# A fused attention and expert-layer kernel on one core: VectorE turns the gelu's result into a token-contiguous array for the down router

## The chip, the cores and the metric

The kernel runs on one core of a Trainium2 chip. Its metric is device microseconds for one execution, all eight batches included. Engines are named as the profile names them: PE (TensorE matmul), PEld (its weight load, which overlaps PE), DVE (VectorE), ACT (ScalarE), POOL (GpSimd, unused after setup) and SP (SyncE, which issues the DMAs).

## What is computed

`x` is 8 batches of 1024 tokens by 128 channels, in float32. The reference is a layer of attention and a layer of experts, each with a norm before and after it and a residual:

```
x = x + layernorm(attn(layernorm(x)))        # 2 heads of 64; layernorm, q/k rmsnorm, softmax, Wo
x = x + layernorm(ffn(layernorm(x)))         # on rows of 1024 = 8 tokens x 128 channels

def kmoe(x_flat, W_router, A, B, scale, bias, d_in1, d_in2, ...):
    logits = x_flat @ W_router.T             # 64 experts
    vals, idx = top_k(logits, 2);  probs = softmax(vals)
    xs = x_flat.reshape(-1, d_in1, d_in2)
    Y = einsum('nkoi,nij,nkpj->nkop', A[idx], xs, B[idx])
    return einsum('nkop,nk->nop', Y, probs).reshape(...) * scale + bias

h = kmoe(x, W_up, A_up, B_up, ...)           # 32x32 -> 64x64 per row
h = gelu(h)
y = kmoe(h, W_down, A_down, B_down, ...)     # 64x64 -> 32x32 per row
```

A batch has 128 such rows (called tokens in the expert layer). The down router's logits are a product of the 4096 values of `h` of each row with `W_down`: a matmul that contracts over all 64 x 64 positions.

## The kernel before, in words

Everything of a batch stays in SBUF. One list of steps, `STEADY`, is a *turn*; `PROGRAM` runs it ten times, and a step written `name.i/a` works in turn `b` on batch `b+a`. So one turn holds the expert layer of batch b, the attention (scores, values, output projection) of batch b+1, the norm, qkv and first scores of batch b+2 and the end of batch b-1. Each engine walks through the same list and does its own part of each step, in that order and no other: **the list is the instruction order of every engine**, and semaphores join them. A wait of one step holds back all later steps of that engine.

Small matmul results go through a `ring` of four PSUM banks. A step that opens a bank waits until the bank's occupant four fills before was emptied (by DVE, "D", or ACT, "A"). `scores` and `values` have banks of their own (`bank0` to `bank3`).

The steps that matter here, with their lines in the profile of before:

- `stage2.0` to `.3` (PE L730): the up layer's second product, 64 x 64 tiles into two ring banks each. DVE adds the bias into `tok` (L562), two instructions a step.
- `gelu.0` to `.3` (ACT L374): gelu in place on a quarter of `tok` each, 1024 elements a partition. `hid` is a view of `tok`: partition = half and column index, free = 64 groups g by 64 positions p, with p contiguous.
- `dlogits.0` to `.7` (PE L742): the down router. For each position p and half h the stationary operand (the weights that are loaded) is `hid[64h.., :, p]`, 64 groups that lie 64 float32 apart (256 bytes), and the moving operand `wdn[64h.., p, :]`. The 128 products of a batch (two instructions each in the trace) accumulate in two banks. It waits for `gelu_ready` of all four gelus.
- `top2.1` (DVE L436 to L448): logits out, the two best experts, their one-hot rows. `route.1` (PE L677) transposes those and waits for them (`hot_ready`).
- `end.1` (DVE L428 to L431) and `rms.0` (DVE L506 to L511): small vector chains of other batches that stand between the stage2 additions and `top2.1` on DVE.
- `dstage1` (PE L756, DVE L567) and `dstage2` (PE L773): the down products. `wo` (PE L657), `norm_y`, `norm2`, `norm1`, `end.0` (DVE L420 and on) lie between them and the next turn's `route.0`.
- `qkv.6`, `.7` (PE L615, ACT L313 and L301, DVE L502) stand between stage2.1 and stage2.2; `oT`, `kT`, `qT` (PE L651, L624) are transposes in the same ring; `scores` is PE L635 with ACT L328, `values` PE L644.

Of the kernel before, what the change touches and what calls it, by code (L numbers as in the profile page):

```python
# [57 lines left out]
for _word in """  # L58
values.1/1 values.2/1 norm1.0/2 norm1.1/2 values.3/1 dstage2.4/-1 scores.3/1 dstage2.5/-1 scores.4/1 dstage2.6/-1 norm2.2
norm2.3 scores.5/1 dstage2.7/-1 values.4/1 values.5/1 values.6/1 values.7/1 xt.0 xt.1 scores.6/1 values.8/1 logits.0 end.0/-1  # L60
top2.0 scores.7/1 xq.0 values.9/1 route.0 xq.1 prob.0 norm1.2/2 values.10/1 values.11/1 norm1.3/2 values.12/1 gather_b.0
gather_b.1 gather_b.2 gather_b.3 values.13/1 values.14/1 values.15/1 scores.8/1 gather_b.4 gather_b.5 xnT.0/2 gather_b.6
scores.9/1 values.16/1 values.17/1 spread.0 gather_b.7 gather_a.0 scores.10/1 gather_a.1 stage1.0 gather_a.2 qkv.0/2 qkv.1/2
values.18/1 gather_a.3 xnT.1/2 stage1.1 gather_a.4 qkv.2/2 qkv.3/2 gather_a.5 values.19/1 stage1.2 qkv.4/2 gather_a.6 gather_a.7
scores.11/1 stage1.3 qkv.5/2 scores.12/1 stage2.0 stage2.1 gelu.0 qkv.6/2 qkv.7/2 values.20/1 stage2.2 stage2.3 end.1/-1 gelu.1
rms.0/2 gelu.2 gelu.3 scores.13/1 values.21/1 values.22/1 values.23/1 dlogits.0 dlogits.1 dlogits.2 dlogits.3 scores.14/1
end.2/-1 dlogits.4 dlogits.5 dlogits.6 dlogits.7 scores.15/1 oT.0/1 top2.1 kT.0/2 route.1 kT.1/2 values.24/1 values.25/1
values.26/1 dgather_a.0 prob.1 dgather_a.1 dgather_b.0 dgather_b.1 values.27/1 dgather_b.2 dgather_a.2 dgather_a.3 dgather_a.4
values.28/1 dgather_a.5 dgather_a.6 values.29/1 dgather_b.3 dgather_b.4 dgather_b.5 values.30/1 dgather_b.6 dgather_a.7
dgather_b.7 values.31/1 spread.1 dstage1.0 dstage1.1 wo.0/1 oT.1/1 dstage1.2 dstage1.3 qT.0/2 end.3/-1 qT.1/2 wo.1/1 dstage2.0  # L70
norm_y.0/1 scores.0/2 norm_y.1/1 dstage2.1 scores.1/2 norm_y.2/1 dstage2.2 values.0/2 end.4/-1 dstage2.3 norm_y.3/1 scores.2/2
norm_y.4/1 norm2.0/1 norm2.1/1
""".split():
# [751 lines left out]
```

## Time and profile before

| | |
|---|---|
| time, median of 3 runs | 890.55 us (887.78 to 893.08) |
| the profiled execution | 890.63 us, of which its span 888.9 us |
| PE busy | 763.1 us (86%), 20896 matmul instructions |
| DVE busy | 654.2 us (74%) |
| ACT busy | 461.7 us (52%) |
| mean granted TensorE clock | 0.948 |
| one turn in the middle | 96.3 to 96.7 us |

Read it so: seven of the eight expert layers run in turns that are full of attention work, and the eighth runs nearly alone at the end. A share over the whole span mixes the two. The busy share of an engine says little by itself; what counts in a turn is which engine waits for which, and the program's list fixes what can fill a wait.

### The profile page before, as it was taken

What the parts mean: (1) busy time and instruction counts of PE and PEld (TensorE: products, weight loads), DVE (VectorE), ACT (ScalarE), POOL (GpSimd) and SP (SyncE); (2) the same over time, 40 slices, a digit from 0 to 9 for tenths busy, and PEclk for the clock granted to TensorE, in tenths of its full rate; (3) what the DMA queues carried; (4) which work ended last, traced back from release to release, by engine and by line L of the source; (5) the groups of instructions that cost most, each with busy time, mean ns of one, the idle gap of its engine ahead of it and who ended that gap; (6) DMA issues with size and microseconds to landing.
All of it is one profiled execution on the core that took longest, in us unless ns stands there. A gap on an engine that the chain in (4) does not pass through costs nothing.

```text
span 888.9 us, 45434 instructions
## 1 busy us (share of the span) xinstructions
PE 763.1 (86%) x20896; PEld 560.9 (63%) x20896; DVE 654.2 (74%) x1889; ACT 461.7 (52%) x905; POOL 0.2 (0%) x4
## 2 busy tenths in 40 slices
PE   3799898989999999989999999999798998857661
PEld 1356465866688657856677657866486657744661
DVE  3877696579968888579858986889657793878453
ACT  4475755537564756457554747475554635340321
POOL 0000000000000000000000000000000000000000
PEclk9799999999999999999999999999999999957875
DMA  9500000000000100010000000010000000000000
GB/s 226 180 2 1 26 2 4 3 8 23 4 4 4 51 3 5 3 52 3 5 3 26 29 3 4 4 52 3 3 4 27 4 4 4 4 26 3 4 27 24
DMA packets 4862, 19.22 MB, mean 22 GB/s; under 512 B 1089, under 2 KB 1601, under 8 KB 4033
## 3 DMA queue, kind: packets, MB, share of 16 engines
q1 hardware_dynamic: 4672, 16.32, 5.9%
q8 instruction: 164, 2.69, 1.3%
q14 instruction: 26, 0.20, 0.1%
HBM read 12.13 MB, written 4.19 MB: 18 GB/s over the span
## 4 chain that ended last, share of the span: by engine, by line
PE 67%; DVE 19%; issue 7%; ACT 5%; DMA 0%; ACTq 0%; DVEq 0%
PE bank L635 13%; PE bank L644 12%; PE ring L742 9%; PE ring L716 6%; PE ring L615 5%; PE ring L756 3%; PE ring L730 3%; DVE bn L420 3%; PE ring L601 3%; PE ring L773 3%; PE ring L597 3%; PE ring L657 2%; ACT y L366 1%; DVE mv L423 1%; PE ring L624 1%
## 5 line engine op out<-in xcount | busy, mean ns | idle before, releaser
L328 ACT ACTIVATE pT<-bank,shift,k_scale 128x512 f32<-128x512 f32 x256 | 185.2, 774 | 144.0 <-PE bank L635 142.9
L635 PE MATMUL bank<-qT,kT 64*128 64x512 f32 x512 | 166.7, 656 | 9.9 <-ACT pT L328 8.9
L644 PEld LDWEIGHTS bank<-vv,pT 128*64 128x64 f32 x4096 | 132.0, 138 | 55.4 <-issue 53.2
L644 PE MATMUL bank<-vv,pT 128*64 128x65 f32 x4096 | 149.9, 225 | 2.1 <-issue 1.0
L742 PEld LDWEIGHTS ring<-wdn,tok 64*64 64x64 f32 x2048 | 76.1, 246 | 8.8 <-issue 5.3
L742 PE MATMUL ring<-wdn,tok 64*64 64x64 f32 x2048 | 78.1, 309 | 2.8 <-ACT tok L374 2.7
L773 PEld LDWEIGHTS ring<-ga,tok 64*32 64x32 f32 x4096 | 45.9, 115 | 52.7 <-issue 51.1
L635 PEld LDWEIGHTS bank<-qT,kT 64*128 64x128 f32 x512 | 49.1, 188 | 45.1 <-ACT pT L328 28.9
L773 PE MATMUL ring<-ga,tok 64*32 64x32 f32 x4096 | 54.2, 204 | 25.3 <-issue 23.9
L716 PE MATMUL ring<-gb,xq 32*32 32x64 f32 x4096 | 55.9, 239 | 14.0 <-issue 10.5
L716 PEld LDWEIGHTS ring<-gb,xq 32*32 32x32 f32 x4096 | 50.1, 143 | 27.0 <-issue 18.1
L555 DVE STREAM_TRANSPOSE ga<-ring 128x512 f32<-128x512 f32 x64 | 66.1, 1078 | 0.0
L555 DVE STREAM_TRANSPOSE gb<-ring 128x512 f32<-128x512 f32 x64 | 61.0, 1052 | 0.5
L313 ACT ACTIVATE sq<-ring 128x256 f32<-128x256 f32 x64 | 25.2, 394 | 64.7 <-PE ring L615 64.5
L562 DVE TENSOR_TENSOR tok<-ring,bup 128x512 f32<-128x512 f32 x64 | 40.4, 684 | 21.7 <-PE ring L730 21.4
L558 DVE TENSOR_TENSOR gb<-ring,pb_up 128x512 f32<-128x512 f32 x64 | 41.2, 686 | 20.2 <-PE ring L716 18.8
L615 PE MATMUL ring<-wqkv,xnT 128*128 128x384 f32 x128 | 53.2, 534 | 0.9 <-ACT xnT L306 0.9
L374 ACT ACTIVATE tok<-tok 128x1024 f32<-128x1024 f32 x32 | 34.1, 1065 | 37.3 <-DVE tok L562 36.5
L436 DVE COPY lg<-ring 128x64 f32<-128x64 f32 x16 | 3.6, 225 | 65.9 <-PE ring L742 56.9
L567 DVE TENSOR_TENSOR tok<-ring,pb_dn 128x512 f32<-128x512 f32 x64 | 40.7, 685 | 9.4 <-PE ring L756 8.4
L730 PE MATMUL ring<-gb,ga 64*64 64x64 f32 x2048 | 36.8, 221 | 11.0 <-issue 9.8
L756 PE MATMUL ring<-gb,tok 64*64 64x64 f32 x2048 | 38.8, 221 | 8.1 <-issue 5.5
(120 smaller groups left out, 1084.8 us busy)
## 6 DMA issues: line engine op xcount, KB each, us to landing
xin<-in_x SPq DMA_DIRECT2D x8, 512.0 KB, 3.4
out<-ydn SPq DMA_DIRECT2D x8, 512.0 KB, 2.8
wdn<-in_w_down SPq DMA_DIRECT2D x1, 2048.0 KB, 22.9
gb<-in_a_up SPq DMA_DIRECT2D x2, 512.0 KB, 9.3
gb<-in_b_up SPq DMA_DIRECT2D x2, 512.0 KB, 12.7
ga<-in_a_down SPq DMA_DIRECT2D x2, 512.0 KB, 15.9
ga<-in_b_down SPq DMA_DIRECT2D x2, 512.0 KB, 19.2
bdn<-in_bias_down SPq DMA_DIRECT2D x1, 512.0 KB, 23.4
```

What stands on the lines that cost most here:

```text
L328: A.activation(pT[:, n % RING, :], banks[h][:, :], ACT.Exp, bias=shift[:, 0:1], scale=k_scale[b % 2][:, i % T, h:h + 1]).then_inc(S["probs ...
L555: V.transpose(to, filled(step, b, i).rearrange("q (p j) -> q p j", j=D1)).then_inc(S["ring_by_D"], 1)
L558: V.tensor_tensor(up_t[:, 8 * i:8 * i + 8, half, :], filled(step, b, 2 * i + half).rearrange("q (g p) -> q g p", g=8), pb_up[:, half, 8 * ...
L567: V.tensor_tensor(hid[:, g:g + 8, :].rearrange("q g (k o) -> q g k o", k=2), filled(step, b, 2 * i + half).rearrange("q (g k o) -> q g k o ...
L615: M(begin(step, b, i)[:, 0:3 * C], xnT[:, i * P:(i + 1) * P], wqkv[:, :], start=True, stop=True).then_inc(S["ring_filled"], 1)
L635: M(banks[h][:, :], kT[DH * h:DH * h + DH, kt * P:(kt + 1) * P], qT[DH * h:DH * h + DH, qh * BANK:(qh + 1) * BANK], start=True, stop=True) ...
L644: last = M(banks[2 + h][G * j:G * j + G, VW * q:VW * q + VW], pT[:, i % RING, P * q + G * j:P * q + G * j + G], vv[b % 2][:, kt, h, :], st ...
L716: last = M(pair[c % 2][to:to + Q, F1 * r:F1 * r + F1], xq[Q * c:Q * c + Q, :, 8 * i + r], up_b[Q * c:Q * c + Q, 8 * i + r, k, :], start=Tr ...
L730: last = M(pair[half][to:to + G, F1 * r:F1 * r + F1], up_a[G * h:G * h + G, half, 8 * i + r, :], up_t[G * h:G * h + G, 8 * i + r, half, :] ...
L742: last = M(ring_bank(step, b, p % 2)[to:to + G, 0:E], hid[G * h:G * h + G, :, p], wdn[G * h:G * h + G, p, :], start=(p < 2), stop=(p >= F1 ...
L756: last = M(pair[half][to:to + G, F1 * r:F1 * r + F1], hid[G * h:G * h + G, g, :], dn_a[G * h:G * h + G, g, :], start=True, stop=True)
L773: last = M(bank[Q * q:Q * q + Q, t % 16 * D1:t % 16 * D1 + D1], hid[G * h:G * h + G, g, k * D1:(k + 1) * D1], dn_b[G * h:G * h + G, turned ...
```

## The change

A new array `tokT` holds the gelu's result with the 64 groups side by side for each position. Four new steps `turn.0` to `.3`, one DVE copy each (128 partitions, 1024 elements), read `hid` with the groups 256 bytes apart and write runs of 8 floats. `dlogits` takes its stationary operand from `tokT`, where the 64 groups are contiguous, and waits for the turns (`hid_turned`) and no longer for the gelus. The matmuls are otherwise the same, in number, shape and order. Lines of the changed kernel are one to five higher from there on: L562 is L563, L742 is L747, L677 is L682.

```
-values.1/1 values.2/1 norm1.0/2 norm1.1/2 values.3/1 dstage2.4/-1 scores.3/1 dstage2.5/-1 scores.4/1 dstage2.6/-1 norm2.2
+dstage2.3/-1 scores.3/1 dstage2.4/-1 scores.4/1 dstage2.5/-1 norm2.1 values.3/1 values.4/1 norm1.0/2 norm1.1/2 norm2.2 norm2.3
...
         tok = sb("tok", [P, G * F1])
+        tokT = sb("tokT", [P, F1, G])
...
-                 "spread_ready", "gelu_ready", "out_ready", "out_stored", "dve_chain"]
+                 "spread_ready", "gelu_ready", "hid_turned", "out_ready", "out_stored", "dve_chain"]
...
+                elif step == "turn":
+                    dve.wait_ge(S["gelu_ready"], 4 * b + i + 1)
+                    V.tensor_copy(tokT.rearrange("q p (s g) -> q p s g", s=2)[:, :, :, 8 * i:8 * i + 8],
+                                  hid.rearrange("q (s g) p -> q p s g", s=2)[:, :, :, 8 * i:8 * i + 8]).then_inc(S["hid_turned"], 1)
...
                 elif step == "dlogits":
                     if i == 0:
-                        pe.wait_ge(S["gelu_ready"], 4 * (b + 1))
+                        pe.wait_ge(S["hid_turned"], 4 * (b + 1))
...
-                            last = M(ring_bank(step, b, p % 2)[to:to + G, 0:E], hid[G * h:G * h + G, :, p], wdn[G * h:G * h + G, p, :],
+                            last = M(ring_bank(step, b, p % 2)[to:to + G, 0:E], tokT[G * h:G * h + G, p, :], wdn[G * h:G * h + G, p, :],
```

The list of steps is written anew. Three places of it matter below. In the rows, a name before the arrow is written and those behind it are read, and x64 counts matmuls of one kind in a row.

PE, from the last qkv steps to `route.1`, before (ring<-gb,ga is stage2, bank<-vv,pT values in eights, bank<-qT,kT scores in twos, ring<-wdn,tok dlogits, ring<-cst,y the oT and ring<-cst,qk the kT transposes, ring<-cst,oh route.1):

```order
L615 MATMUL ring<-wqkv,xnT 128x384 x2
L644 MATMUL bank<-vv,pT 64x65 x8
L730 MATMUL ring<-gb,ga 64x64 x64
L635 MATMUL bank<-qT,kT 128x512 x2
L644 MATMUL bank<-vv,pT 64x65 x24
L742 MATMUL ring<-wdn,tok 64x64 x64
L635 MATMUL bank<-qT,kT 128x512 x2
L742 MATMUL ring<-wdn,tok 64x64 x64
L635 MATMUL bank<-qT,kT 128x512 x2
L651 MATMUL ring<-cst,y 128x128 x4
L624 MATMUL ring<-cst,qk 128x128 x4
L677 MATMUL ring<-cst,oh 128x128 x2
```

and in the change:

```order
L620 MATMUL ring<-wqkv,xnT 128x384 x2
L735 MATMUL ring<-gb,ga 64x64 x64
L656 MATMUL ring<-cst,y 128x128 x4
L649 MATMUL bank<-vv,pT 64x65 x56
L640 MATMUL bank<-qT,kT 128x512 x2
L747 MATMUL ring<-wdn,tokT 64x64 x64
L640 MATMUL bank<-qT,kT 128x512 x2
L747 MATMUL ring<-wdn,tokT 64x64 x64
L640 MATMUL bank<-qT,kT 128x512 x2
L629 MATMUL ring<-cst,qk 128x128 x8
L682 MATMUL ring<-cst,oh 128x128 x2
```

The values step that stood between qkv.7 and stage2.2 is gone from there; seven values steps and the oT transposes, instead of three values steps, stand between stage2.3 and dlogits; and both kT transposes now stand ahead of route.1.

DVE, the same place, before (tok<-ring,bup are the stage2 additions, ssq the qkv sums; the last two rows are the first of `end.1`):

```order
L562 TENSOR_TENSOR tok<-ring,bup 128x512 x4
L502 TENSOR_REDUCE ssq<-sq 128x4 x2
L562 TENSOR_TENSOR tok<-ring,bup 128x512 x4
L428 TENSOR_SCALAR rv<-mv 128x8
L411 TENSOR_SCALAR rs<-rv 128x8
```

and in the change:

```order
L563 TENSOR_TENSOR tok<-ring,bup 128x512 x4
L567 COPY tokT<-tok 128x128x8
L503 TENSOR_REDUCE ssq<-sq 128x4 x2
L563 TENSOR_TENSOR tok<-ring,bup 128x512 x4
L567 COPY tokT<-tok 128x128x8 x3
L429 TENSOR_SCALAR rv<-mv 128x8
```

One turn stands ahead of the qkv sums and three behind the last addition; `end.1`, `rms.0` and `top2.1` follow on DVE as before.

DVE, from the first dstage1 evacuation (tok<-ring,pb_dn) to the first norm of the attention output (bn<-y), before (y<-ring,bo_rows is wo, xnT<-ring is oT.1, qT<-ring is qT.1):

```order
L567 TENSOR_TENSOR tok<-ring,pb_dn 128x512 x4
L528 TENSOR_TENSOR y<-ring,bo_rows 128x512
L526 COPY xnT<-ring 128x512
L567 TENSOR_TENSOR tok<-ring,pb_dn 128x512 x4
L517 COPY qT<-ring 128x512
L528 TENSOR_TENSOR y<-ring,bo_rows 128x512
L420 BN_STATS bn<-y 128x6 x8
```

and in the change:

```order
L518 COPY qT<-ring 128x512
L527 COPY xnT<-ring 128x512
L572 TENSOR_TENSOR tok<-ring,pb_dn 128x512 x4
L529 TENSOR_TENSOR y<-ring,bo_rows 128x512 x2
L421 BN_STATS bn<-y 128x6 x8
L424 BN_AGGR mv<-bn 128x2 x8
L572 TENSOR_TENSOR tok<-ring,pb_dn 128x512 x4
```

The qT and oT copies moved ahead of dstage1, and the norm's statistics ahead of the second half of dstage1's evacuations.

## Rows read from the trace of the kernel before

**Rows 1.** Stretch view of one turn: PE, PEld, DVE, ACT, POOL busy; PE clock; DMA.

```profile
546.70:643.00 96.30, 88.69 (x2521) 65.88 (x2520) 74.48 (x221) 54.91 (x111) 0.00 (x0) 1.00 0.04 15
```

**Rows 2.** Waits of PE in that turn: us in total, times, longest.

```profile
PE ring L716 <- issue: 3.7, 2, 2.1
PE ring L677 <- DVE oh L448: 1.1, 1, 1.1
```

**Rows 3.** Groups by line and shape, whole span: busy, mean ns; idle before, releaser.

```profile
L742 PE MATMUL ring<-wdn,tok 64*64 64x64 f32 x2048 | 78.1, 309 | 2.8 <-ACT tok L374 2.7
L742 PEld LDWEIGHTS ring<-wdn,tok 64*64 64x64 f32 x2048 | 76.1, 246 | 8.8 <-issue 5.3
...
L756 PE MATMUL ring<-gb,tok 64*64 64x64 f32 x2048 | 38.8, 221 | 8.1 <-issue 5.5
...
L730 PE MATMUL ring<-gb,ga 64*64 64x64 f32 x2048 | 36.8, 221 | 11.0 <-issue 9.8
...
L730 PEld LDWEIGHTS ring<-gb,ga 64*64 64x64 f32 x2048 | 33.2, 135 | 18.5 <-issue 12.0 <-DVE gb L558 5.3 <-DVE tok L562 0.6
```

**Rows 4.** Weight loads of 32 columns: L716 128 bytes apart, L773 contiguous.

```profile
L716 PEld LDWEIGHTS ring<-gb,xq 32*32 32x32 f32 x4096 | 50.1, 143 | 27.0 <-issue 18.1
...
L773 PEld LDWEIGHTS ring<-ga,tok 64*32 64x32 f32 x4096 | 45.9, 115 | 52.7 <-issue 51.1
```

**Rows 5.** Timeline of PE, stage2 to route.1: start, us, what, idle before.

```profile
537.18 2.10 PE L730 MATMUL ring<-gb,ga 64*64 64x64 f32 x128
539.21 1.56 PE L615 MATMUL ring<-wqkv,xnT 128*128 128x384 f32 x4
...
542.73 1.16 PE L730 MATMUL ring<-gb,ga 64*64 64x64 f32 x64 [0.22 <-ACT vv L301]
...
546.66 4.92 PE L742 MATMUL ring<-wdn,tok 64*64 64x64 f32 x128
...
557.38 1.13 PE L635 MATMUL bank<-qT,kT 64*128 64x512 f32 x4
...
559.66 0.44 PE L677 MATMUL ring<-cst,oh 128*128 128x128 f32 x2
559.94 0.60 PE L624 MATMUL ring<-cst,qk 128*128 128x128 f32 x4
560.47 1.62 PE L644 MATMUL bank<-vv,pT 128*64 128x65 f32 x48
```

**Rows 6.** Timelines of DVE and of ACT in the same stretch.

```profile
538.38 2.48 DVE L562 TENSOR_TENSOR tok<-ring,bup 128x512 f32<-128x512 f32 x4 [1.25 <-PE ring L730]
...
542.51 2.69 DVE L562 TENSOR_TENSOR tok<-ring,bup 128x512 f32<-128x512 f32 x4
...
557.48 0.23 DVE L436 COPY lg<-ring 128x64 f32<-128x64 f32 x1 [6.28 <-PE ring L742]
...
540.10 1.06 ACT L374 ACTIVATE tok<-tok 128x1024 f32<-128x1024 f32 x1
```

**Rows 7.** DVE groups nearest to a turn copy, and the qkv sums, whole span.

```profile
L502 DVE TENSOR_REDUCE ssq<-sq 128x4 f32<-128x256 f32 x64 | 24.9, 407 | 18.3 <-ACT sq L313 17.5
...
L481 DVE STREAM_TRANSPOSE ydn<-ring 128x1024 f32<-128x1024 f32 x8 | 15.7, 1965 | 18.0 <-PE ring L773 18.0
...
L484 DVE TENSOR_TENSOR ydn<-ydn,bdn 128x1024 f32<-128x1024 f32 x8 | 9.8, 1225 | 0.3
...
L404 DVE TENSOR_SCALAR ga<-ga,bits 128x2048 f32<-128x2048 f32 x2 | 2.6, 1286 | 0.1
```

**Rows 8.** Timelines of PE and DVE in the last batch's expert layer.

```profile
829.42 9.54 PE L742 MATMUL ring<-wdn,tok 64*64 64x64 f32 x256 [2.66 <-ACT tok L374]
...
825.79 2.48 DVE L562 TENSOR_TENSOR tok<-ring,bup 128x512 f32<-128x512 f32 x4 [1.30 <-PE ring L730]
```

**Rows 9.** Timelines, the turn before: first dstage1 evacuation on DVE, route.0 on PE.

```profile
473.15 2.56 DVE L567 TENSOR_TENSOR tok<-ring,pb_dn 128x512 f32<-128x512 f32 x4
...
507.38 0.44 PE L677 MATMUL ring<-cst,oh 128*128 128x128 f32 x2 [0.19 <-DVE oh L448]
```

More of the change, by code:

```diff
@@ L58 @@
 for _word in """
-values.1/1 values.2/1 norm1.0/2 norm1.1/2 values.3/1 dstage2.4/-1 scores.3/1 dstage2.5/-1 scores.4/1 dstage2.6/-1 norm2.2
-norm2.3 scores.5/1 dstage2.7/-1 values.4/1 values.5/1 values.6/1 values.7/1 xt.0 xt.1 scores.6/1 values.8/1 logits.0 end.0/-1
-top2.0 scores.7/1 xq.0 values.9/1 route.0 xq.1 prob.0 norm1.2/2 values.10/1 values.11/1 norm1.3/2 values.12/1 gather_b.0
-gather_b.1 gather_b.2 gather_b.3 values.13/1 values.14/1 values.15/1 scores.8/1 gather_b.4 gather_b.5 xnT.0/2 gather_b.6
@@ L63 @@
[L63 to L71, printed above, removed]
@@ L72 @@
-norm_y.4/1 norm2.0/1 norm2.1/1
+dstage2.3/-1 scores.3/1 dstage2.4/-1 scores.4/1 dstage2.5/-1 norm2.1 values.3/1 values.4/1 norm1.0/2 norm1.1/2 norm2.2 norm2.3
+values.5/1 scores.5/1 dstage2.6/-1 dstage2.7/-1 xt.0 xt.1 end.0/-1 scores.6/1 values.6/1 values.7/1 logits.0 scores.7/1
+values.8/1 values.9/1 top2.0 xq.0 route.0 scores.8/1 prob.0 xq.1 gather_b.0 gather_b.1 gather_b.2 gather_b.3 norm1.2/2 norm1.3/2
+values.10/1 values.11/1 values.12/1 values.13/1 spread.0 gather_b.4 scores.9/1 gather_b.5 xnT.0/2 gather_b.6 gather_b.7
@@ new lines @@
+values.14/1 values.15/1 xnT.1/2 qkv.0/2 qkv.1/2 gather_a.0 scores.10/1 stage1.0 gather_a.1 qkv.2/2 qkv.3/2 qkv.4/2 stage1.1
+values.16/1 gather_a.2 gather_a.3 gather_a.4 scores.11/1 stage1.2 gather_a.5 qkv.5/2 values.17/1 gather_a.6 gather_a.7 stage1.3
+scores.12/1 stage2.0 gelu.0 stage2.1 turn.0 qkv.6/2 qkv.7/2 gelu.1 stage2.2 stage2.3 gelu.2 oT.0/1 values.18/1 values.19/1
+gelu.3 values.20/1 turn.1 values.21/1 values.22/1 values.23/1 values.24/1 turn.2 turn.3 scores.13/1 end.1/-1 dlogits.0 rms.0/2
@@ new lines @@
+dlogits.1 dlogits.2 dlogits.3 end.2/-1 scores.14/1 dlogits.4 dlogits.5 dlogits.6 dlogits.7 scores.15/1 top2.1 kT.0/2 kT.1/2
+route.1 values.25/1 prob.1 values.26/1 values.27/1 dgather_b.0 dgather_b.1 dgather_b.2 dgather_b.3 values.28/1 dgather_a.0
+dgather_a.1 dgather_b.4 dgather_b.5 values.29/1 dgather_a.2 dgather_a.3 dgather_a.4 dgather_a.5 values.30/1 dgather_b.6
+values.31/1 dgather_a.6 dgather_a.7 dgather_b.7 qT.0/2 spread.1 qT.1/2 oT.1/1 dstage1.0 dstage1.1 wo.0/1 wo.1/1 norm_y.0/1
+dstage1.2 scores.0/2 dstage1.3 end.3/-1 values.0/2 values.1/2 scores.1/2 norm_y.1/1 dstage2.0 norm_y.2/1 dstage2.1 end.4/-1
@@ L73 @@
+norm_y.3/1 scores.2/2 dstage2.2 norm_y.4/1 norm2.0/1 values.2/2
 """.split():
```

## The prediction, made before the run

> **What bounds the kernel now.** I read one turn in the middle first, since seven of the eight expert layers run in such turns. The stretch view gives 96.3 us with PE busy for 88.7 and DVE for 74.5, the clock granted in full [rows 1]. The view of waits then says what PE's remaining time is: the largest wait that names another engine is 1.1 us, and the rest is mostly "issue", in which nothing that the profile shows holds it [rows 2]. So in a turn PE waits for almost nobody: **PE's own work sets the turn**, and time taken out of PE is worth its face value as long as no other engine then comes late. The engine to watch is DVE: it waits 6.28 us for the end of `dlogits` in front of `top2.1` [rows 6], which is most of the room it has in this part of the turn.
>
> The groups show why `dlogits` is a target. L742, L730 and L756 are the same matmul by shape and count (64x64 by 64x64, 2048 instructions), but L742 holds PE for 78.1 us and the two others for 36.8 and 38.8; its weight load takes 246 ns and that of L730 135 [rows 3]. What differs is the address step of the weights: 256 bytes from column to column in L742, 4 in the others. A second pair points the same way: at 32 columns a step of 128 bytes takes 143 ns (L716) and a step of 4 takes 115 (L773) [rows 4].
>
> A page's rule speaks against the change here. The Trainium skill, page "TensorE: Matmul & The Clock Gate", section "LDWEIGHTS (loading the stationary operand)", has the load last P/1.2 ns with P the number of columns and no term for their step; for 64 columns that is an estimate of 53 ns before and after, and nothing would be gained on PE. The trace has two durations for 64 columns and disagrees. The page "Advanced Engine Details and Errata", section "SBUF Cachelines", has a penalty wherever each access meets another 16-byte line, with which the two pairs of rows agree.
>
> **PE's part.** A `dlogits` of one batch runs from 546.66 to 557.38 with one scores step inside. A scores step is 1.13 us (its row at 557.38), so `dlogits` itself is 10.72 - 1.13 = 9.6 us. At the pace of stage2, 128 instructions from 537.18 to 539.21, i.e. 2.03 us, its 256 would take 4.06 us [rows 5]. I take this pace because stage2 uses the same four 64x64 corners of the array in the same rotation. The accumulation over p is no reason for less that I can see in the rows; values accumulates too. To it comes what stage2 pays and `dlogits` so far does not: 9.8 us of "issue" over eight batches for L730 and 5.5 for L756 [rows 3], so 0.7 to 1.2 us a batch where many short matmuls follow each other. I take 0.9. PE thus gets back 9.6 - 5.0 = 4.6 us a batch.
>
> **The price of a turn copy.** No row shows DVE reading SBUF with a wide step. The lower bound is L404, one contiguous source, 2048 elements in 1286 ns: half of it is 0.65 us. The upper is L481, 1024 elements with a step on both sides, 1.97 us. Between them lies L484, 1024 elements at about one a cycle, 1.23 us [rows 7]. I take 1.23, since the writes are runs of 8 and only the reads are spread, and keep both ends.
>
> By the section on cachelines named above each element of the copy meets a line of its own, which would push the price to the upper end; what the change saves on PE would then come back on DVE, and the sum would be that of the dear turn below (886) in place of 863. No row here shows it.
>
> **The stretch from stage2.0 to route.1,** with 537.18 as zero. Before: stage2.3 starts at 5.55, after ACT has freed qkv.7's bank; `dlogits` ends at 20.20; route.1 starts at 22.48 [rows 5]. The change brings three more values steps (0.54 each, a third of 1.62) and one more transpose step (kT.1, 0.53) into it, so the same content costs 24.6 before.
>
> In the change ACT's order up to there stays, so stage2.3 again runs from 5.55 to 6.7. PE then has oT.0 (0.53), seven values (3.78) and a scores step (1.13) and could start `dlogits` at 12.1. DVE: the first four additions end at 3.68; gelu.0 ends at 3.98 (540.10 + 1.06) [rows 6]; turn.0 to 5.2; two qkv sums of 0.41 [rows 7] to 6.0; four additions, 2.48, to 8.5. gelu.3 on ACT needs the last of these and ends near 9.6, hidden by turn.1 and turn.2; the three turns end at 12.2. So **PE waits 0.1 us** for the new array, because the seven values steps cover it. Without that cover it would be 5.5 us. Then both go on: PE has `dlogits` 4.06 + 0.9 and a scores step, to 18.3; DVE has `end.1` and `rms.0`, which before ran from 545.20 to 551.20 (when it began to wait) [rows 6], 6.0 us, to 18.2. From there to route.1 DVE needs 2.28 as before (557.38 to 559.66), and PE has scores.15 and both kT (2.2) meanwhile. route.1 starts at 20.6. **The saving is 24.6 - 20.6 = 4.0 us a turn**, and DVE's 6 us of waiting are used up.
>
> Queues: SP and POOL are not touched. What is queued behind a turn on DVE is the next addition or `end.1`; ACT waits for these only through gelu and the norm's second half, and both have slack here.
>
> **The other moves.** The norm's statistics stand ahead of half of dstage1's evacuations. From dstage1's first evacuation to route.0 DVE took 34.2 us, and PE waited 0.19 us at the end of it [rows 9] (1.1 in the next turn [rows 2]). The change takes two copies of 512 out of DVE there (2 x 0.62, a quarter of 2.48) and three transpose steps out of PE (3 x 0.53): DVE comes 0.3 us later against PE. I charge 0.3 a turn. The dgather steps alternate between DVE and ACT as before, with one values step less; I cost them at nothing, since PE's own work covers them, and the step that left is 0.54 us of cover; gone, it would cost that a turn.
>
> **The last batch** has no values to hide behind. DVE's additions end at 828.27, three turns at 1.23 end at 831.96, where `dlogits` began at 829.42 [rows 8]: 2.5 us later. `dlogits` is 9.54 - 4.06 - 0.9 to 2 shorter. Net 1.5 us gained.
>
> **The sum,** against the profiled execution's 890.6 us (the median of the runs shown is 890.55): 7 x 4.0 + 1.5 - 7 x 0.3 = 27.4. That is **863 us**.
>
> **Rivals.**
> *A cheap turn.* At 0.65 the turns end at 10.3 and `rms.0` at 16.3, so PE is never late: route.1 at 19.4 without issue idle to 20.3 with it, 4.3 to 5.2 saved a turn; the last batch starts 0.6 later and gains 3.4. 7 x 4.7 + 3.4 - 2.1 = 34, so 856; with no issue idle 852. For it: DVE's contiguous row. Against it: the wide step. 0.21.
> *A dear turn.* At 1.97 turn.0 ends at 5.95, the additions at 9.25, the turns at 15.2, `rms.0` at 21.2 and route.1 starts at 23.5: PE waits 3.1 us at `dlogits`, and 1.1 is saved a turn. The last batch loses 0.8. 7.7 - 0.8 - 2.1 = 4.8, so 886. DVE becomes the bound. 0.16.
> *The other moves cost 2 us a turn and not 0.3,* because DVE without its 6 us of room comes late at route.0 or dstage2.0: 7 x 1.7 = 12 more, 875. For it: PE already waits up to 1.1 at route.0. Against it: the DVE chain there is the same work, less two copies. 0.12.
> *The weights' step is not what makes L742 slow* (the accumulation, say), the change doesn't do what it says, and `dlogits` stays at 9.6. Then it ends at 12.2 + 9.6 + 1.1 = 22.9 and route.1 starts at 25.2 against 24.6: 0.6 a turn lost, 0.3 for the other moves, 2.5 in the last batch: 7 x 0.9 + 2.5 = 9, so 899, slower. It decides from about 8.7 us a `dlogits` upwards. The two pairs of rows speak against it. 0.05.
> The rule on LDWEIGHTS named above would give this last time.
>
> **How the numbers follow.** The forecast, 857 to 870, has 0.46. The range reaches over the cheap turn (without its best end) and the dear one without its far end: 850 to 885. It leaves out the slower case, about 0.03 below and 0.08 of the dear turn above. A measurement of this kernel tells about 0.5% from no change, 886.1 to 895.1. Faster: forecast, cheap turn, other moves and most of the dear turn, 0.88; same: the rest of the dear turn and some of the last rival, 0.07; slower: 0.05.
>
> **What would show it.** L747's weight load near 135 ns and its PE time near 36 to 40 us show the first step right; 246 ns shows the last rival. The mean of the copy L567 chooses among the three prices. DVE's wait in front of `top2.1` should fall from 6.3 us to under 1; a wait of PE at L747 for `tokT` above 1 us a turn means that the turns are late, and waits of PE at L682 or L778 above 1.5 us that DVE now sets the turn. A turn of 92 to 93 us fits the sum. I would be wrong on the size if PE's "issue" idle grew all over the turn, since faster matmuls use instructions up faster, or if PE lost its clock in a new wait.

## The result, and the profile after

The changed kernel takes **874.85 us** (median; 873.06 to 883.35) beside 890.9 us for the kernel before, measured with it: ratio 0.9861, 95% interval 0.9828 to 0.9893 (the two medians alone give 0.982). Two later comparisons, on two chips, gave 877.25 us beside 896.78, ratio 0.9783 (0.9715 to 0.9851), and 872.78 us beside 890.64, 0.9785 (0.9736 to 0.9835). So it is 1.4 to 2.2% faster; the forecast was 3.1%. The time lies in the range of 850 to 885 us but not in the forecast of 857 to 870, and by the medians 16, 20 and 18 us of the 27.4 arrived. As the kernel before differs by up to 0.8% from chip to chip, times from different chips are best compared by their ratios to it.

The profiled execution took 875.47 us, 15.2 less than that of before; its span is 873.7 us, with a mean granted clock of 0.921. PE's part of the page, and the queue that brings its instructions (see below):

```profile
PE 728.8 (83%) x20896; PEld 523.3 (60%) x20896; DVE 680.3 (78%) x1921; ACT 459.7 (53%) x905; POOL 0.2 (0%) x4
...
q8 instruction: 164, 2.69, 1.3%
```

PE is busy for 34.3 us less (763.1 before), which is more than the span fell by; the clock was 0.948 before. The groups of the down router and its neighbours, whole span (busy, mean ns; idle before, releaser), answer to [rows 3, 4]:

```profile
L747 PE MATMUL ring<-wdn,tokT 64*64 64x64 f32 x2048 | 36.5, 228 | 5.1 <-DVE tokT L567 4.4 <-issue 0.7
L747 PEld LDWEIGHTS ring<-wdn,tokT 64*64 64x64 f32 x2048 | 34.1, 142 | 16.3 <-issue 8.5 <-DVE tokT L567 7.6
...
L778 PE MATMUL ring<-ga,tok 64*32 64x32 f32 x4096 | 54.5, 209 | 34.1 <-issue 27.9 <-DVE tok L572 5.9
L649 PE MATMUL bank<-vv,pT 128*64 128x65 f32 x4096 | 150.5, 227 | 9.5 <-issue 7.3
L567 DVE COPY tokT<-tok 128x1024 f32<-128x1024 f32 x32 | 33.0, 1075 | 0.0
```

The weight load of `dlogits` went from 246 to 142 ns and its hold on PE from 78.1 to 36.5 us, 41.6 us in all. A turn copy takes 1.08 us. In the list of waits the array is waited for once, in the last batch:

```profile
PE ring L778 <- DVE tok L572: 5.9, 5, 3.8
PE ring L747 <- DVE tokT L567: 4.4, 1, 4.4
```

The stretch in which I had worked out the saving is that of [rows 5, 6]; here are the same places of the changed kernel, PE first and DVE behind it:

```profile
530.66 2.54 PE L735 MATMUL ring<-gb,ga 64*64 64x64 f32 x128
...
542.59 2.37 PE L747 MATMUL ring<-wdn,tokT 64*64 64x64 f32 x128
...
546.58 2.14 PE L747 MATMUL ring<-wdn,tokT 64*64 64x64 f32 x128
...
550.93 0.44 PE L682 MATMUL ring<-cst,oh 128*128 128x128 f32 x2
```

```profile
534.67 1.08 DVE L567 COPY tokT<-tok 128x1024 f32<-128x1024 f32 x1
...
538.72 3.08 DVE L567 COPY tokT<-tok 128x1024 f32<-128x1024 f32 x3
...
548.75 0.23 DVE L437 COPY lg<-ring 128x64 f32<-128x64 f32 x1 [0.96 <-PE ring L747]
```

From stage2.0 to route.1 it takes 550.93 - 530.66 = 20.27 us, where I had 20.6; DVE's wait fell from 6.28 to 0.96. So the stretch went as forecast, and the loss must be in the rest of the turn.

The turn that I had taken from the kernel before is not a whole one: [rows 1] begins with a `dlogits` and ends at 643.00, in the middle of stage2; the next `dlogits` starts at 647.85. The whole turn (columns as in [rows 1]):

```profile
546.66:647.85 101.19, 92.07 (x2615) 68.37 (x2612) 77.57 (x231) 57.17 (x114) 0.00 (x0) 1.00 0.04 14
```

It has 7.2 us of issue idle. So "one turn in the middle" of 96.3 us and the sign "a turn of 92 to 93 us" compare with the wrong base; the sum doesn't use them. The first six turns before take 94.7 to 101.2 us, 97.8 in the mean, and 3.7 less would have been 94.1.

These are the means over the first six turns (start of one `dlogits` to that of the next, from the starts in the trace; the third column is experiment e3 below, the new list without the array). The rest is what lies between `route.1` and the next stage2.0:

| us a turn | before | after | new list, old `dlogits` |
|---|---|---|---|
| whole turn | 97.8 | 95.5 | 100.7 |
| stage2.0 to route.1 | 23.3 | 21.1 | 25.4 |
| the rest | 74.5 | 74.5 | 75.3 |
| "issue" idle of PE | 5.3 | 7.6 | 7.3 |
| time at the lower clock (1.2 GHz) | 0.6 | 4.0 | 6.8 |
| in the rest: PE busy | 69.1 | 66.7 | 67.5 |
| in the rest: "issue" idle of PE | 4.3 | 6.7 | 6.7 |
| in the rest: waits of PE that end on DVE | 0.6 | 0.6 | 0.8 |

The new list moves 2.15 us of PE work (three values steps and a transpose step) out of the rest into the stretch, so the rest should have fallen to 72.4. It is 74.5, with the array and without it 75.3. **The rest of the turn became 2.1 us dearer by the new list,** and the last three rows say by what: PE's busy time fell by 2.5 us, a little more than was moved out, the waits for DVE stayed, and the issue idle grew by 2.4 us. Two more traces of the changed kernel have 6.3 us of it in the rest; two of the old list with the array (e2 below) have 3.8 and 4.2. By stages, over the whole turn, it went from 0.2 to 1.2 us at the values, from 1.8 to 2.7 at `dstage2` and from 1.3 to 2.1 at the up layer's first product (L716, now L721).

Three of the stretch views of whole turns show that it isn't in every turn:

```profile
348.90:442.00 93.10, 85.53 (x2614) 61.99 (x2612) 81.11 (x239) 57.20 (x113) 0.00 (x0) 1.00 0.05 15
442.00:542.60 100.60, 89.49 (x2617) 63.61 (x2615) 80.68 (x233) 57.22 (x113) 0.00 (x0) 0.95 0.04 14
542.60:635.30 92.70, 86.45 (x2615) 62.48 (x2613) 80.68 (x238) 56.97 (x113) 0.00 (x0) 0.98 0.05 15
```

Two turns take some 93 us. The one between them has the same steps and takes 100.6 (98.6 and 97.1 in the two other traces, longer than its neighbours there too): 9.9 us of issue in place of 5.3 and 4.8, and 10.2 us at the lower clock in place of 0 and 3.4.

**What the issue idle is.** In the same long turn PE runs through `dstage2` (L778), scores (L640) and values (L649); the number behind the x counts matmuls, and each has one weight load with it:

```profile
470.01 0.90 PE L778 MATMUL ring<-ga,tok 64*32 64x32 f32 x82 [0.38 <-DVE tok L572]
473.37 0.86 PE L778 MATMUL ring<-ga,tok 64*32 64x32 f32 x46 [2.46 <-issue]
474.15 2.08 PE L640 MATMUL bank<-qT,kT 64*128 64x512 f32 x4
476.16 0.95 PE L778 MATMUL ring<-ga,tok 64*32 64x32 f32 x64
477.04 0.68 PE L649 MATMUL bank<-vv,pT 128*64 128x65 f32 x14
478.21 0.27 PE L649 MATMUL bank<-vv,pT 128*64 128x65 f32 x2 [0.49 <-issue]
478.41 0.76 PE L778 MATMUL ring<-ga,tok 64*32 64x32 f32 x64
479.10 1.13 PE L640 MATMUL bank<-qT,kT 64*128 64x512 f32 x4
480.16 0.70 PE L778 MATMUL ring<-ga,tok 64*32 64x32 f32 x58
481.95 0.26 PE L778 MATMUL ring<-ga,tok 64*32 64x32 f32 x6 [1.09 <-issue]
```

Between the stop at 470.91 and that at 477.72 PE executed 46 + 4 + 64 + 14 = 128 matmuls, between that and the next 2 + 64 + 4 + 58 = 128: 256 instructions with the loads, both times. And PE's instruction queue, q8 on the page, brought 164 packets of 16 KB, one for each 256 of PE's 41,792 instructions. In the stretch from 517 to 529 there are two of them: they start at 518.72 and 525.36 by their records, 0.98 and 1.25 us later they have landed, and PE, which stopped at 519.35 and 526.23, goes on at 521.04 and 527.98. All 42 issue idles of over 0.3 us in the first six turns end 1.19 to 1.68 us after such a packet landed. Consecutive packets there never start less than 3.33 us apart before the change and 3.35 after it (3.23 in the closest of the other traces).

The places of the stops show it without any durations. Count the instructions that PE has executed in the trace (the matmuls, the loads and 391 others of its sequencer) up to the end of each issue idle of over 0.3 us: all 54 in the changed kernel stand 193 or 194 behind a multiple of 256, and each time that multiple is 256 for each packet landed so far. The same holds for all 44 before and for every one in the other eleven traces. Of the 43 waits of that length for another engine in the changed kernel, one stands at such a place. **So an issue idle is PE with the last landed packet used up.** A turn has 5273 instructions, 20.6 packets, so that the packets end at other steps in each turn, which fits that turns with the same steps differ.

The Trainium skill, page "Runtime: NRT & Kernel Launch", section "Instruction fetch mechanics", says that an engine's instructions are fetched in blocks of 256 by its own DMA queue and that the cost is mostly hidden; the trace agrees on the blocks and not on the hiding, with 63 us of issue idle here. Behind some of the longer stops the clock fell. Stretch views around the same two (clock in the third column from the right):

```profile
515.00:521.00 6.00, 3.61 (x128) 2.10 (x127) 3.22 (x4) 1.45 (x2) 0.00 (x0) 1.00 0.01 3
522.00:524.00 2.00, 2.00 (x17) 0.92 (x17) 1.95 (x4) 0.58 (x3) 0.00 (x0) 0.50 0.00 0
525.00:527.50 2.50, 1.23 (x96) 1.09 (x95) 1.95 (x2) 0.00 (x0) 0.00 (x0) 1.00 0.03 7
529.00:531.00 2.00, 2.00 (x16) 0.50 (x18) 1.04 (x2) 0.17 (x1) 0.00 (x0) 0.50 0.05 8
```

What this costs a step stands in the timeline above: two scores steps of four matmuls take 2.08 us at 474.15, at 1.2 GHz, and 1.13 at 479.10. But in the kernel before PE stopped for 2.06 us until 633.87, and the scores step at 635.01 took 1.13 us: which stops lower the clock isn't shown. Nor does the lower clock show as a loss in the changed kernel's busy time of PE in the rest.

### The profile page after: what moved, and what is told of

Same layout as the page of the kernel before. It is cut to its first block, busy times and chain, and to the rows that moved or that the text cites. A ratio compares the mean times of both kernels' runs of the same rounds, so it can differ in the third digit from the quotient of the medians.

```text
span 873.7 us, 45473 instructions
## 1 busy us (share of the span) xinstructions
PE 728.8 (83%) x20896; PEld 523.3 (60%) x20896; DVE 680.3 (78%) x1921; ACT 459.7 (53%) x905; POOL 0.2 (0%) x4
## 4 chain that ended last, share of the span: by engine, by line
PE 65%; DVE 19%; issue 9%; ACT 5%; DMA 0%; DVEq 0%; ACTq 0%
PE bank L640 14%; PE bank L649 13%; PE ring L721 6%; PE ring L778 5%; PE ring L620 4%; PE ring L602 3%; PE ring L735 3%; PE ring L747 3%; PE ring L761 3%; PE ring L606 3%; DVE bn L421 2%; DVE tok L572 2%; ACT pT L329 2%; DVE gb L556 2%; DVE tok L563 1%
## 5 line engine op out<-in xcount | busy, mean ns | idle before, releaser
L640 PE MATMUL bank<-qT,kT 64*128 64x512 f32 x512 | 167.0, 674 | 9.3 <-ACT pT L329 8.5
L649 PEld LDWEIGHTS bank<-vv,pT 128*64 128x64 f32 x4096 | 133.8, 140 | 46.3 <-issue 36.9
L649 PE MATMUL bank<-vv,pT 128*64 128x65 f32 x4096 | 150.5, 227 | 9.5 <-issue 7.3
L778 PEld LDWEIGHTS ring<-ga,tok 64*32 64x32 f32 x4096 | 47.3, 121 | 62.5 <-issue 61.8
L778 PE MATMUL ring<-ga,tok 64*32 64x32 f32 x4096 | 54.5, 209 | 34.1 <-issue 27.9
L721 PEld LDWEIGHTS ring<-gb,xq 32*32 32x32 f32 x4096 | 51.0, 143 | 40.7 <-DVE ga L556 16.3
L721 PE MATMUL ring<-gb,xq 32*32 32x64 f32 x4096 | 56.9, 245 | 18.8 <-issue 12.3
L640 PEld LDWEIGHTS bank<-qT,kT 64*128 64x128 f32 x512 | 48.2, 192 | 40.7 <-ACT pT L329 24.4
L375 ACT ACTIVATE tok<-tok 128x1024 f32<-128x1024 f32 x32 | 34.1, 1065 | 34.6 <-DVE tok L563 34.3
L563 DVE TENSOR_TENSOR tok<-ring,bup 128x512 f32<-128x512 f32 x64 | 40.2, 684 | 14.5 <-PE ring L735 14.5
L620 PE MATMUL ring<-wqkv,xnT 128*128 128x384 f32 x128 | 50.1, 520 | 0.0
L735 PEld LDWEIGHTS ring<-gb,ga 64*64 64x64 f32 x2048 | 36.3, 141 | 20.7 <-issue 8.8
L735 PE MATMUL ring<-gb,ga 64*64 64x64 f32 x2048 | 40.1, 228 | 9.0 <-issue 7.0
L367 ACT ACTIVATE ydn<-ydn,factor 128x128 f32<-128x128 f32 x64 | 26.2, 488 | 35.3 <-DVE factor L432 35.3
L747 PEld LDWEIGHTS ring<-wdn,tokT 64*64 64x64 f32 x2048 | 34.1, 142 | 16.3 <-issue 8.5
L761 PEld LDWEIGHTS ring<-gb,tok 64*64 64x64 f32 x2048 | 33.2, 134 | 16.2 <-issue 13.4
```

The lines of the kernel that those rows point to most:

```text
L563: V.tensor_tensor(hid_block(f), filled(step, b, f).rearrange("q (g p) -> q g p", g=8), bup[:, :].unsqueeze(1).broadcast_to([P, 8, F1]), AL ...
L620: M(begin(step, b, i)[:, 0:3 * C], xnT[:, i * P:(i + 1) * P], wqkv[:, :], start=True, stop=True).then_inc(S["ring_filled"], 1)
L640: M(banks[h][:, :], kT[DH * h:DH * h + DH, kt * P:(kt + 1) * P], qT[DH * h:DH * h + DH, qh * BANK:(qh + 1) * BANK], start=True, stop=True) ...
L649: last = M(banks[2 + h][G * j:G * j + G, VW * q:VW * q + VW], pT[:, i % RING, P * q + G * j:P * q + G * j + G], vv[b % 2][:, kt, h, :], st ...
L721: last = M(pair[c % 2][to:to + Q, F1 * r:F1 * r + F1], xq[Q * c:Q * c + Q, :, 8 * i + r], up_b[Q * c:Q * c + Q, 8 * i + r, k, :], start=Tr ...
L735: last = M(pair[half][to:to + G, F1 * r:F1 * r + F1], up_a[G * h:G * h + G, half, 8 * i + r, :], up_t[G * h:G * h + G, 8 * i + r, half, :] ...
```

## The experiments

My theory, **S**: PE gets its instructions in packets of 256, the next one not sooner than about 3.3 us after the last; stages of many short matmuls use them up faster and stall, above all once `dlogits` is faster. The rivals: **D**, DVE with its 33 us of copies now binds; **O**, the new order costs by itself, whatever the array does; and later **W**, only PE's own columns and its waits on other engines count, and issue idle merely takes the place of other idle.

**e1: the turn copies only in the first batch.** Later batches use the stale array, so the down router's answers belong to batch 0.

```diff
-                elif step == "turn":
+                elif step == "turn" and b == 0:
...
-                        pe.wait_ge(S["hid_turned"], 4 * (b + 1))
+                        pe.wait_ge(S["gelu_ready"], 4 * (b + 1))
+                        if b == 0:
+                            pe.wait_ge(S["hid_turned"], 4)
```

> The change, with the four turn copies done for the first batch only: later batches read the first batch's tokT, so the later batches' down routing is left wrong and only the copies' time is taken out. Theory S (instruction supply: dlogits really lost 41 us of PE, and about 25 us of it came back because PE's instructions land 256 at a time, at least 3.3 us apart, and long stalls are followed by stretches at the lower clock): the copies lie beside other work, the time stays at 868 to 876, 'issue' idle of PE stays above 55 us in all. Rival D (the copies fill DVE and DVE now sets the turn): 850 or less, with the issue idle unchanged.

Measured: 869.49 us, ratio 0.9755 (0.9714 to 0.9796). 28 copies of 1.08 us, 30 us of DVE's work, were left out; the time is 3 to 8 us below the changed kernel's three medians, which come from other executions and partly other chips, and the intervals of the ratios overlap with two of the three. The mean of the first six turns is 95.8 us, 95.5 in the changed kernel. Who waits in front of `top2.1` shows why: DVE merely waits longer for `dlogits`, 37.9 us in eight batches where it waits 18.0 in the changed kernel. D falls: in the steady turns the copies are hidden.

**e2: the list of before, with the turns.** One turn behind gelu.0, three behind gelu.3, and `end.1` and `rms.0` behind them; all else as before. (From here on the cuts show the words of the list that differ; the list breaks its lines elsewhere.)

```diff
-stage2.0 stage2.1 gelu.0 qkv.6/2 qkv.7/2 values.20/1 stage2.2 stage2.3 end.1/-1 gelu.1 rms.0/2 gelu.2 gelu.3
+stage2.0 stage2.1 gelu.0 turn.0 qkv.6/2 qkv.7/2 values.20/1 stage2.2 stage2.3 gelu.1 gelu.2 gelu.3 turn.1 turn.2 turn.3 end.1/-1 rms.0/2
```

> tokT and the turns as in the change, but the list of steps as before it, with turn.0 behind gelu.0, turns 1 to 3 behind gelu.3 and end.1 and rms.0 behind them. Theory S: the loss is not in the new list, so 868 to 882 (the old list has less to cover the turns, 1 to 2 us a turn), with issue idle above 55 us. Rival O (the new list is what costs, the array alone is worth the predicted 27): 858 to 866.

**e3: the new list without the turns,** `dlogits` from `hid` as before.

```diff
-scores.12/1 stage2.0 gelu.0 stage2.1 turn.0 qkv.6/2 qkv.7/2 gelu.1 stage2.2 stage2.3 gelu.2 oT.0/1 values.18/1 values.19/1
-gelu.3 values.20/1 turn.1 values.21/1 values.22/1 values.23/1 values.24/1 turn.2 turn.3 scores.13/1 end.1/-1 dlogits.0 rms.0/2
+scores.12/1 stage2.0 gelu.0 stage2.1 qkv.6/2 qkv.7/2 gelu.1 stage2.2 stage2.3 gelu.2 oT.0/1 values.18/1 values.19/1
+gelu.3 values.20/1 values.21/1 values.22/1 values.23/1 values.24/1 scores.13/1 end.1/-1 dlogits.0 rms.0/2
```

> The new list without the turns, dlogits reading hid 256 bytes apart as before. Theory S: PE's work is that of before, dlogits is slow and leaves time for instructions to land: 886 to 896, issue idle 40 to 55 us. Rival O: the new list costs 1.5 to 2 us a turn, so 901 to 907. If the new list were better by itself: below 884.

Measured: e2 869.47 us, 0.9761 (0.9731 to 0.9791); e3 **908.46 us, 1.0209 (1.0158 to 1.026)**. The four corners:

| | old `dlogits` | turned array |
|---|---|---|
| old list | 1 | 0.9761 |
| new list | 1.0209 | 0.9861, 0.9783, 0.9785 |

The array alone is worth 2.4%; the new list alone costs 2.1%, 18.6 us, just above O's range. S's range was missed by over 10 us: the stalls don't need the faster `dlogits`, the list brings them on its own. Nor does the array bring any in the old list: issue is 50.3 us in e2, 54.0 in a second trace of it and 52.8 before. In the old list the array has a price that the new list takes away. Waits of PE in e2:

```profile
PE ring L778 <- issue: 20.9, 19, 2.3
PE ring L747 <- DVE tokT L567: 16.1, 8, 4.4
```

The first is 25.2 in the second trace. 16.1 us of waiting for the array, against 4.4 in the changed kernel; and in e3, with no array to wait for, only the new list's price is left:

```profile
PE ring L773 <- issue: 29.5, 20, 2.9
...
PE bank L644 <- issue: 7.3, 8, 1.9
...
PE ring L773 <- DVE tok L567: 5.9, 6, 3.5
```

Before, these three were 23.9, 1.0 and 1.4. By the totals of the profiled spans e3 is 19.5 us longer than before: 4.8 more of PE's busy time, 7.7 of issue, 8.3 of waits that end on DVE, 1.4 less of those on ACT. Most of these waits on DVE lie outside the six turns of the table, in which they grew by 0.4 us a turn. Against e2 the changed kernel has 12.4 more of issue, 9.3 less of waits on DVE and 1.7 more on ACT. So **the new list buys off the wait for the array and pays about the same in stalls.**

**e2 and the changed kernel side by side.**

> The list of before with the turns once more, beside the changed kernel on the same chip. If the new list costs time with the turns too: 5 to 9 us below the changed kernel, ratio to the kernel before 0.973 to 0.979. If the two earlier calls differed by their chips only: within 2 us of the changed kernel.

> The changed kernel a third time, as the other side of that comparison: ratio to the kernel before 0.978 to 0.987.

Measured on one chip, six executions each: e2 870.94 us (868.23 to 874.26), the changed kernel 872.78 us (871.79 to 875.69). Within 2 us: the gap of 5 us between the first medians doesn't show side by side, and whether the old list with turns is better stays open.

**e4: `dstage2` spread.** The changed list with dstage2.1, .3, .6 and .7 moved so that a scores or values step stands between any two.

```diff
-norm_y.1/1 dstage2.0 norm_y.2/1 dstage2.1 end.4/-1 norm_y.3/1 scores.2/2 dstage2.2 norm_y.4/1 norm2.0/1 values.2/2
-dstage2.3/-1 scores.3/1 dstage2.4/-1 scores.4/1 dstage2.5/-1 norm2.1 values.3/1 values.4/1
...
-norm2.3 values.5/1 scores.5/1 dstage2.6/-1 dstage2.7/-1
+norm_y.1/1 dstage2.0 norm_y.2/1 scores.2/2 dstage2.1 end.4/-1 norm_y.3/1 values.2/2 dstage2.2 norm_y.4/1 norm2.0/1
+scores.3/1 dstage2.3/-1 values.3/1 dstage2.4/-1 scores.4/1 dstage2.5/-1 norm2.1 values.4/1
...
+norm2.3 dstage2.6/-1 scores.5/1 values.5/1 dstage2.7/-1
```

> The change with the same instructions and the same work, but the steps dstage2.1, .3, .6 and .7 moved so that a scores or values step, which use few instructions for their time, stands between any two dstage2 steps. Theory S: issue idle at dstage2 falls from 28 us to 15 to 20 and the time by 4 to 12 us, 863 to 871. Rivals D and O (DVE or other waits set the turn): unchanged, 872 to 878, or slower.

Measured: 885.19 us, 0.9918 (0.9874 to 0.9962), and a miss: it gained nothing. Its ratio is above the changed kernel's three, though its interval overlaps with one of theirs, and L778's issue is 28.3 us, where the changed kernel's traces have 25.8 to 27.9. A scores step is four matmuls and lasts 1.1 us, so with one between two `dstage2` steps 256 instructions are still executed in less than 3.33 us (the timeline above has 2.65 us, from 478.21 to 480.86, with one in it). I had not counted that. Whether it is slower than the changed kernel, and why, stays open.

**e5w: half as many instructions, the same columns; e5: half of both.** These test S against W, beside the changed kernel on the same chip.

```diff
+                        wide = D1 if t % 16 == 15 else 2 * D1
-                        for k in range(2):
+                        for k in range(1):
...
-                                    last = M(bank[Q * q:Q * q + Q, t % 16 * D1:t % 16 * D1 + D1], hid[G * h:G * h + G, g, k * D1:(k + 1) * D1],
+                                    last = M(bank[Q * q:Q * q + Q, t % 16 * D1:t % 16 * D1 + wide], hid[G * h:G * h + G, g, k * D1:(k + 1) * D1],
-                                             dn_b[G * h:G * h + G, turned, k * D1:(k + 1) * D1], start=(k == 0), stop=(k == 1))
+                                             dn_b[G * h:G * h + G, turned, 0:wide], start=True, stop=True)
```

e5 has only `for k in range(1)` and the same start and stop. Both leave out half of `dstage2`'s weight loads along with its matmuls, so its hold on PE may fall by that too; what tests S is the issue idle.

> The changed kernel once more, beside the three others of this call, which are read against it. Both theories: 870 to 880 us, by the runs so far.

> The changed kernel with the base's second stage down (dstage2) in half as many matmuls, each of twice the columns: TensorE's columns in it stay as they were (but for one matmul in 16), its instructions go from 1024 to 512 a batch. It leaves out the second half of the contraction, and its columns are those of other tokens. Theory S (a packet of 256 TensorE instructions comes no faster than one in 3.3 us, so stages of many short matmuls stall in 'issue'): two packets less a batch; L778's issue idle, 27.9 us in the changed kernel, falls below 14 us, and half-clock stretches become fewer; the time is 12 to 30 us below the changed kernel's of this call, about 847 to 863 us. Rival W (only TensorE's own columns and its waits on other engines count, and the issue idle moves elsewhere): within 5 us of it, about 870 to 880 us.

> The changed kernel with the base's second stage down (dstage2) over the first half of its contraction only: half the matmuls at their old size, 512 TensorE instructions less a batch, and at 13.2 ns for each of the 256 matmuls left out 3.4 us of TensorE's work less a batch, 27 us in the eight. Theory S: the saving of the version with wide matmuls and the 27 us on top of it at most, since packets that are executed faster stall more: 25 to 50 us below the changed kernel of this call, about 825 to 850 us. Rival W: 20 to 27 us below it, about 848 to 855 us. Against the version with wide matmuls, theory S expects less than the 27 us (10 to 20 us), rival W the full 20 to 27 us.

Measured: changed kernel 877.25 us (873.36 to 878.7), e5w **863.36** (859.05 to 867.0), e5 **865.59** (862.55 to 871.47). With its columns kept and its instructions halved, `dstage2` gives 13.9 us; W's "within 5 us" falls. With a half of its columns taken too it gives nothing more: e5 is not below e5w, where W had 20 to 27 us and S itself 10 to 20. Here are `dstage2`'s groups in e5w, 64 and 32 columns wide, and its scores:

```profile
L640 PE MATMUL bank<-qT,kT 64*128 64x512 f32 x512 | 182.7, 702 | 17.5 <-ACT pT L329 16.4 <-DVE qT L518 0.9
...
L779 PE MATMUL ring<-ga,tok 64*32 64x64 f32 x1920 | 41.6, 239 | 5.8 <-DVE tok L572 5.4 <-issue 0.3
...
L779 PE MATMUL ring<-ga,tok 64*32 64x32 f32 x128 | 4.6, 195 | 1.8 <-issue 1.8
```

and `dstage2` in e5:

```profile
L778 PE MATMUL ring<-ga,tok 64*32 64x32 f32 x2048 | 29.7, 208 | 11.7 <-issue 6.2 <-DVE tok L572 5.3
```

q8 brings 148 packets in place of 164. Against the trace of the changed kernel on the same chip, `dstage2`'s issue idle goes from 27.2 to 2.1 us, as S says, and its hold on PE from 53.4 to 46.2. But three fifths of these 32 us come back at the scores: they hold PE for 182.7 us in place of 171.5 and wait 16.4 us for ACT's exp in place of 8.1. The half-clock time did not fall, as S had expected; it is 139 us in both, and more of it now lies on the scores (37 us, and 28 in the changed kernel). In e5 it is 156 us, and the granted clock, 0.893 to 0.911, is the lowest of all kernels here; that may be why e5 gains nothing over e5w, but no run tests it.

In the last batch `dstage2` runs by itself, and there the packets can be read from PE's timeline alone. In the changed kernel, at 1.2 GHz, 128 matmuls or 256 instructions take 1.9 us, and then PE stops until the next packet has landed:

```profile
846.23 1.93 PE L778 MATMUL ring<-ga,tok 64*32 64x32 f32 x128 [1.51 <-issue]
849.98 1.94 PE L778 MATMUL ring<-ga,tok 64*32 64x32 f32 x128 [1.81 <-issue]
```

In e5w the first run, 126 wide matmuls at 1.2 GHz, takes 3.41 us and the stop behind it 0.31; the next one, at 2.4 GHz, takes 1.94 us and the stop behind it 1.53:

```profile
842.16 3.41 PE L779 MATMUL ring<-ga,tok 64*32 64x64 f32 x126 [0.99 <-DVE tok L572]
845.88 1.94 PE L779 MATMUL ring<-ga,tok 64*32 64x32 f32 x128 [0.31 <-issue]
849.35 0.24 PE L779 MATMUL ring<-ga,tok 64*32 64x32 f32 x2 [1.53 <-issue]
```

From the last `dlogits` to the end e5w takes 48.7 us, the changed kernel 54.4 on that chip (57.0 and 57.3 in its other traces); the six steady turns are 1.5 us shorter each. So the packets are shown to stall `dstage2`; behind them stand the exp and the clock, and no one cost explains the whole turn.

**e8 and e9: less waiting for the array in e2.** e8 puts values.24 ahead of `dlogits.0`; e9 puts turn.1 ahead of stage2's last additions.

```diff
-values.23/1 dlogits.0
+values.23/1 values.24/1 dlogits.0
```

> The list of before with the turns (the version at 869.5 us in the earlier call), with values.24 put ahead of dlogits.0. There TensorE waited 16.1 us in eight batches for the last turn ahead of dlogits (L747 for tokT), 1.7 us a turn in the first seven; a values step is about 0.5 us of TensorE's work and moves only in place. Theory: the wait shrinks by 0.5 us a batch, 864 to 868 us beside some 869 us for the version without it. Rival: the exp of head 24 isn't done by then and TensorE waits for ScalarE in place of VectorE, or packets bind: 869 to 873 us.

```diff
-stage2.2 stage2.3 gelu.1 gelu.2 gelu.3 turn.1 turn.2 turn.3
+stage2.2 gelu.1 turn.1 stage2.3 gelu.2 gelu.3 turn.2 turn.3
```

> The list of before with the turns, and turn.1 put ahead of the last piece of stage2 in VectorE's order: in the version without that, VectorE stood idle 1.16 us there, made the last two tok pieces, and then all three turns in one stretch of 3.0 us, while TensorE waited for the last of them 1.7 us a turn (16.1 us in eight batches). Theory: one copy of 1.0 us goes into the idle time, the wait falls by 0.7 to 1 us a turn, 862 to 867 us beside 869.5 us. Rival: the time given back comes as 'issue' or a later wait on VectorE, since instruction packets and not the wait bind that stretch: 867 to 871 us.

Measured: e8 871.57 us (869.45 to 872.91), 0.9723 (0.9659 to 0.9787); e9 873.07 us (869.71 to 878.96), 0.9783 (0.9735 to 0.9832). e8 lies in the range of its rival and e9 above both of its ranges. In e8 the wait for the array fell from 16.1 to 13.3 us, less than the 0.5 us a batch that I had given it, and issue was 53.6 us (50.3 and 54.0 in e2's two profiles). In e9 the wait did not fall at all:

```profile
PE ring L747 <- DVE tokT L567: 16.6, 8, 5.0
```

so one copy ahead of the last additions delays them by as much as it saves: in an undisturbed turn the last addition ends 9.1 us behind the start of stage2.0, where it ended at 8.1 in e2, and the last copy at 11.3 where it ended at 11.0. e8 has the lowest ratio of the kernels that leave nothing out, and all its runs lie below all of the changed kernel's on that chip (from 873.36); but the intervals of the two ratios overlap, so it is the better candidate and not a shown gain.

## Why the prediction was right and where it failed

- **PE's part: right.** `dlogits` was to take 4.06 us and 0.9 of issue a batch. In the turn shown it takes 2.37 + 2.14 = 4.5, one scores step between them aside, and no issue; its weight load of 142 ns (median 135) is about L730's 135. The rule on LDWEIGHTS in the Trainium skill (page "TensorE: Matmul & The Clock Gate", section "LDWEIGHTS (loading the stationary operand)"), by which nothing was to be gained, falls: 246 and 142 ns for the same 64 columns.
- **The price of a turn: near,** 1.075 us where 1.23 was taken. The cachelines rule of the Trainium skill (page "Advanced Engine Details and Errata", section "SBUF Cachelines") has a penalty here without a size. The 1.97 us of the upper end are not borne out; whether a smaller penalty is in the 1.075 us isn't shown, since no contiguous copy of this kind was run, and per 1024 elements L484 took 1.23 us and L404 0.64 [rows 7]. The cheap and the dear turn are both out.
- **The stretch: right.** 20.6 us forecast; 20.27 in the turn shown, 21.1 in the mean. Against e3, which has the same content, the array saves 25.4 - 21.1 = 4.4 us (4.38 over seven turns), where 4.0 was forecast. PE waits for the array in no steady turn. The turn read beforehand has a shorter stretch than the mean, 22.5 us where that is 23.3, and so has the one shown after it; the difference is little touched by that.
- **The last batch: right in sign, half the size.** PE waits 4.41 us for the array, 1.75 more than before [rows 8] (2.5 forecast), and from the start of `dlogits` to the end the kernel takes 57.0 us in place of 59.5, 2.5 less (4.0 forecast): 0.7 gained net, where I had 1.5. The same piece takes 54.4 and 57.3 us in the two other traces, so the size is uncertain.
- **"The other moves" failed.** I charged 0.3 us a turn for the rest of the new list; it is 2.1 by the table above, all of it issue idle (4.3 to 6.7 us a turn in the rest), and 18.6 us in the whole by e3. The working looked only at DVE coming late at route.0, and there nothing happened (L682 waits 6.1 us in all, 6.8 before). It took issue as time in which nothing holds PE, and didn't ask of each place where steps were moved how fast PE would use up its instructions. That they come in packets and that PE stops where one ends is shown above; which of the moves costs how much is not. The rows to ask with were there: "issue" is the largest wait in [rows 2], and the issue idle of L730 and L756 in [rows 3] was taken as a property of those stages, from which I gave `dlogits` 0.9 us a batch; it got 0.7 in all eight. L773, which I left as it was, went from 23.9 to 27.9, and the values from 1.0 to 7.3 (27.2 and 25.8, 8.2 and 9.1 in the other traces).
- The rival that the other moves cost 2 us a turn gave 875, the time measured, and 2.1 a turn. That is luck: its mechanism, DVE late at route.0 or dstage2.0, is at most a small part (L778's wait for `tok` went from 1.4 to 5.9 us, 3.8 of it one wait at 758 us, behind the six turns). What did happen is what the last sentence of the prediction names: issue grew over the turn, and PE's clock fell more often. I had named it as what would make me wrong and gave it neither a price nor a chance; and the reason that I gave there, faster matmuls, isn't it, since the new list brings the stalls with the old `dlogits` and the old list doesn't bring them with the new one.

The balance of the two spans: 34.3 us less of PE's busy time, of which `dlogits` alone is 41.6; 9.9 more of issue, 10.8 more of waits that end on DVE (the array's 4.4 and L778's 4.5 among them), 2.4 less on ACT, 0.8 other. That is 15.2. By place, the six turns gave 13.6 us (22.2 by the forecast's 3.7 a turn), the seventh 1.1 and the piece from the last `dlogits` to the end 2.5; the first `dlogits` came 2.0 us later, for which the prediction had no term. How the 7.3 us between 41.6 and 34.3 divide between the lower clock and matmuls that overlap at the edges of groups, the trace doesn't tell.

## What to carry to other kernels

Where an engine's instruction stream is dense, count instructions as well as their time: split PE's order into runs of 256 and see which of them take less than the closest distance of two instruction packets (3.2 to 3.4 us here); there PE stops, and half as many instructions in one such stage were worth 13.9 us (e5w, which leaves out half of the product). When a change comes with a new order, price the order alone, over the whole turn, before the edit: e3 does it with one kernel, and shows two effects of opposite sign where the sum shows a small gain. A stationary operand whose columns lie apart was worth one copy on another engine here, 2.4% even in the old list, which left 1.7 us of that copy uncovered in a turn.
